# A fused Mamba scan and mixture of experts on one core: the dt product, the D*u term and part of the y and xb work move to other engines, and every job gets a new step

## What was changed

The dt product (job DELTA) was a float32 matmul with 16 rows. Now dt_low is computed three times by a widened x_proj (80 output rows instead of 48), split into a rounded and a rest part, and one f32r matmul over 80 stacked rows gives the product; VectorE has one more subtraction per chunk. The four D*u matmul groups with a diagonal matrix go; ScalarE multiplies u by D in place (4 instructions per chunk), VectorE adds it where it multiplied by silu(z) before, and GpSimd multiplies by silu(z) in an instruction of its own (4 per chunk). Of the 64 y sums of a chunk, 9 go from VectorE to a ScalarE product (`y_part`) and a GpSimd addition; of the 64 xb products, 19 go from GpSimd to ScalarE. `acc` has two buffers and starts from x by a DMA; `xin` has one; `scaled` has four buffers instead of two. Every `Q_...` table has new step numbers.

```diff
-Q_XNT = ((0,), (1,))
-Q_GT = (1,)
-Q_YG = ((2,), (4,), (5,), (7,))
-Q_XC = ((6, 7), (8, 9), (14, 15), (18, 19))
-Q_LOGIT = (10, 11)
-Q_LOGIT_TURN = (20,)
-Q_OUT = ((12, 13, 14), (16, 17, 18), (20, 21, 22), (22, 23, 24))
-Q_Z = ((24, 25), (30, 31), (32, 33), (34, 35))
-MOE_STEPS = [q for q in range(26, 64) if not 30 <= q <= 35]
-Q_MOE = tuple(zip(MOE_STEPS[0::2], MOE_STEPS[1::2]))
-
-MOE_POOL = tuple(range(16))
-MOE_DVE = tuple(i for i in range(16) if i not in MOE_POOL)
-Q_XD = (35, 36, 38, 39)
-Q_BC = (41,)
-Q_DT = ((43,), (45,), (47,), (49,))
-Q_DUT = ((57,), (58,), (59,), (60,))
-
-Q_CONV = (10, 14, 18, 23)
+N_SCALED = 4
+
+
+Q_XNT = ((2,), (3,))
+Q_GT = (2,)
+Q_YG = ((1,), (3,), (6,), (6,))
+Q_XC = ((7, 7), (8, 9), (14, 15), (19, 22))
+Q_LOGIT = (8, 11)
+Q_LOGIT_TURN = (23,)
+Q_OUT = ((11, 12, 13), (10, 15, 15), (17, 17, 18), (21, 23, 23))
+Q_Z = ((26, 26), (28, 30), (31, 33), (33, 33))
+Q_MOE = ((27, 27), (27, 28), (35, 37), (35, 39), (41, 41), (41, 42), (43, 44), (46, 46), (47, 47), (49, 50), (53, 54), (55, 55), (55, 56), (56, 57), (59, 61), (62, 63))
+Q_XD = (34, 35, 37, 39)
+Q_BC = (53,)
+Q_DT = ((42,), (42,), (44,), (49,))
+Q_DUT = ((57,), (58,), (61,), (62,))
+
+
+Q_CONV = (9, 11, 18, 25)
 N_TOP2, N_SHARE = 12, 6
-Q_TOP2 = tuple((21 + i // 2, i % 2) for i in range(N_TOP2))
-Q_E2 = 28
-Q_SHARE = tuple((30 + i // 2, i % 2) for i in range(N_SHARE))
-Q_SILU = 32
-Q_SILU_Z = 39
-Q_MIN = (45, 47, 49, 51)
-Q_SP = (46, 48, 50, 52)
-Q_MAX = (49, 51, 53, 55)
-Q_DTU = (50, 52, 54, 56)
-Q_STATS = (42, 44, 46, 49)
-Q_AGGR = 50
-Q_NORM = 52
-Q_XB0 = 60
+Q_TOP2 = ((23, 0), (23, 1), (24, 0), (24, 1), (25, 0), (25, 1), (26, 0), (26, 1), (27, 0), (27, 1), (28, 0), (28, 1))
+Q_E2 = 32
+Q_SHARE = ((33, 0), (33, 1), (34, 0), (34, 1), (35, 0), (35, 1))
+Q_SILU = 33
+Q_SILU_Z = 37
+Q_MIN = (42, 48, 48, 51)
+Q_SP = (47, 49, 50, 52)
+Q_MAX = (48, 51, 52, 53)
+Q_DTU = (53, 54, 55, 56)
+Q_UD = (58, 61, 61, 62)
+Q_STATS = (31, 33, 37, 42)
+Q_AGGR = 55
+Q_NORM = 57
+Q_XB0 = 58
+
+
+
+Y_POOL = ((1, 3), (3, 1), (4, 2), (4, 3), (5, 1), (8, 3), (10, 0), (11, 1), (14, 1))
+
+
+XB_ACT = ((1, 0), (1, 2), (1, 3), (2, 2), (2, 3), (3, 1), (3, 3), (4, 3), (5, 0), (6, 1), (7, 0), (7, 2), (8, 1), (9, 0), (10, 3), (12, 1), (13, 3), (14, 0), (15, 3))
+
 
 XNT, LOGIT, LOGIT_TURN, XC, XDBL, BC, DELTA, DUT = "xnT", "logit", "logit_turn", "xc", "xd", "bc", "dt", "duT"
 GT, YG, OUT, Z, MOE = "gT", "yg", "out", "z", "moe"
...
-        acc = sb("acc", [P, TB, DM])
-        scaled = sb("scaled", [P, 2, DM])
+        acc = sb("acc", [P, 2, TB, DM])
+        scaled = sb("scaled", [P, N_SCALED, DM])
...
+                (s_xp[0:R, :], x_proj_w[0:R, :]),
+                (s_xp[B0:B0 + NSTATE, :], x_proj_w[R:R + NSTATE, :]),
+                (s_xp[2 * R:3 * R, :], x_proj_w[0:R, :]),
+                (s_xp[C0:C0 + NSTATE, :], x_proj_w[R + NSTATE:XD, :]),
+                (s_xp[LO0:LO0 + R, :], x_proj_w[0:R, :]),
+                (s_dt[:, :, 0:R], dt_proj_w.rearrange("(a p) r -> p a r", p=P)),
+                (s_dt[:, :, 2 * R:3 * R], dt_proj_w.rearrange("(a p) r -> p a r", p=P)),
+                (s_dt[:, :, LO0:LO0 + R], dt_proj_w.rearrange("(a p) r -> p a r", p=P)),
...
             def load(f):
 
+                wait(sp, norm_chain, f.count(N_NORM))
+                sp.dma_start(xin[:], x_v[f.index]).then_inc(x_loaded, 16)
+
+            def start_acc(f):
+
                 for t in range(TB):
-                    if not (f.is_int() and f.index < 2):
-                        wait(sp, *moe_added_at(f.step(-2), t, 0))
-                        apart(sp, passed)
-                sp.dma_start(xin[:, f.part, :, :], x_v[f.index]).then_inc(x_loaded[f.part], 16)
+                    wait(sp, out_stored[t], f.count(16, -16))
+                sp.dma_start(acc[:, f.part, :, :], x_v[f.index]).then_inc(acc_loaded, 16)
...
+            def gate_y(b, t):
+                pool.wait_ge(yd_ready, b.count(TB, t + 1))
+                pool.wait_ge(sz_ready, b.count(1, 1))
+                cols = slice(t * P, (t + 1) * P)
+                pool.tensor_tensor(wide[:, :, cols], wide[:, :, cols], sz[:, :, cols], ALU.mult).then_inc(yg_ready, 1)
+
             def scale_b(ck, n, t):
 
-                if n == 0:
+                if (n, t) in XB_ACT:
+                    return
+                if n == min(m for m in range(NSTATE) if (m, t) not in XB_ACT):
                     pool.wait_ge(duT_ready, ck.count(TB, t + 1))
                     pool.wait_ge(bc_ready, ck.count(1, 1))
                     apart(pool, passed)
-                if t == 0:
+                if t == min(s for s in range(TB) if (n, s) not in XB_ACT):
 
                     wait(pool, x_filled, ck.count(STEPS, DT * (n - 1)))
                     apart(pool, passed)
-                pool.tensor_scalar(xb[:, n % 2, t, :], duT[:, t, :], bc[:, ck.part, t, R + n:R + n + 1],
+                pool.tensor_scalar(xb[:, n % 2, t, :], duT[:, t, :], bc[:, ck.part, t, n:n + 1],
                                    1.0, ALU.mult, ALU.mult).then_inc(xb_ready, 1)
 
+            def add_part(ck, n, t):
+
+                i = TB * n + t
+                pool.wait_ge(*h_taken(ck, i))
+                pool.wait_ge(*y_done(ck, i - TB))
+                pool.tensor_tensor(yT[:, t, :], yT[:, t, :], y_part[:],
+                                   ALU.add).then_inc(y_pooled, 1)
+
...
-                            wait(pool, out_stored[t], ck.count(16))
+                            pool.wait_ge(acc_loaded, ck.count(16, 16))
                         else:
-                            pool.wait_ge(*moe_added_before(ck, i, j))
+                            pool.wait_ge(*(moe_added_at(ck, i, 0) if j else moe_added_at(ck, i - TB, 1)))
                         pool.wait_ge(*moe_scaled_at(ck, i, j))
-                        pool.tensor_tensor(acc[:, t, :], xin[:, ck.part, t, :] if e == 0 else acc[:, t, :],
-                                           scaled[:, j, :], ALU.add).then_inc(moe_added_pool, 1)
+                        pool.tensor_tensor(acc[:, ck.part, t, :], acc[:, ck.part, t, :],
+                                           scaled[:, unit(i, j) % N_SCALED, :], ALU.add).then_inc(moe_added, 1)
...
                     bank = take(f, (XDBL, 0))
-                    act.copy(xdT[:], bank[0:XD, :]).then_inc(xd_ready, 1)
+                    act.copy(xdR[0:XDS, :], bank[0:XDS, :]).then_inc(xd_ready, 1)
+                    act.copy(xdT, bank[0:BCR, :]).then_inc(xd_ready, 1)
                 if q == Q_BC[0] + 1:
...
+            def scale_y(ck, n, t):
+
+                i, part = TB * n + t, Y_POOL.index((n, t))
+                act.wait_ge(h_filled, ck.count(STEPS, i + 1))
+                wait(act, y_pooled, ck.count(len(Y_POOL), part))
+                act.activation(y_part[:], ps_h[t % 2][:], ACT.Identity,
+                               scale=bc[:, ck.part, t, C0 - R + n:C0 - R + n + 1]).then_inc(y_scaled, 1)
+
+            def scale_b(ck, n, t):
+
+                if (n, t) not in XB_ACT:
+                    return
+                act.wait_ge(duT_ready, ck.count(TB, t + 1))
+                act.wait_ge(bc_ready, ck.count(1, 1))
+
+                wait(act, x_filled, ck.count(STEPS, DT * (n - 1)))
+                act.activation(xb[:, n % 2, t, :], duT[:, t, :], ACT.Identity,
+                               scale=bc[:, ck.part, t, n:n + 1]).then_inc(xb_act_ready, 1)
 
             def scale_expert(ck, q):
 
-                for i, j in product(MOE_POOL, range(2)):
+                for i, j in product(range(N_PAIR), range(2)):
                     if q == min(Q_MOE[i][-1] + 1 + j, STEPS - 1):
                         e, t = i // TB * 2 + j, i % TB
-                        if i == MOE_POOL[0] and j == 0:
+                        if i == 0 and j == 0:
                             act.wait_ge(gate_chain, ck.count(N_GATE, N_GATE))
 
-                        if i != MOE_POOL[0]:
-                            act.wait_ge(*moe_added_at(ck, MOE_POOL[MOE_POOL.index(i) - 1], j))
-                        elif not (ck.is_int() and ck.index == 0):
-                            act.wait_ge(*moe_added_at(ck.step(-1), MOE_POOL[-1], j))
+                        wait(act, moe_added, ck.count(N_UNIT, unit(i, j) + 1 - N_SCALED))
                         act.wait_ge(side_filled, side_count(ck, (MOE, i)))
...
                         front(f, q)
+                        if 0 <= q - Q_XB0 < TB:
+                            scale_b(f, 0, q - Q_XB0)
+                        for k in range(DT):
+                            if q == Q_UD[k]:
+
+                                act.wait_ge(du_ready, f.count(DT, DT))
+                                act.activation(u[:, f.part, k, :], u[:, f.part, k, :], ACT.Identity,
+                                               scale=d_col[:, k:k + 1]).then_inc(ud_ready, 1)
...
+                if q == Q_XD[-1] + 1:
+                    bank = ps_f[front_bank(f, (XDBL, 0))]
```

(86 more changed lines are left out.)

105 lines of the change are left out of this document (61 added, 44 removed).

## The computation

```python
xn  = layernorm(x)
xc, z = split((xn @ fc1_w.T + fc1_b) @ in_proj_w.T)            # 512 channels each
u   = silu(causal_conv_4_taps(xc) + conv_b)
dt_low, Bm, Cm = split(u @ x_proj_w.T)                         # 16, 16, 16 columns
dt  = softplus(dt_low @ dt_proj_w.T + dt_proj_b)
h   = exp(dt * A) * h + (dt * u) * Bm                          # 16 states per channel, along the sequence
y   = sum over states of h * Cm, plus u * D
out = ((y * silu(z)) @ out_proj_w.T) @ fc2_w.T + fc2_b
moe = top-2 gates (renormalised) * (xn @ We + be)
return x + out + moe
```

## Where the time went without the edit

| | before |
|---|---|
| median of three runs | 4645.5 us |
| the profiled execution | 4643.32 us |
| its span | 4641.5 us |
| TensorE (PE) busy | 4110.3 us, 89% |
| VectorE (DVE) busy | 4108.8 us, 89% |
| GpSimd (POOL) busy | 3196.3 us, 69% |
| ScalarE (ACT) busy | 2877.6 us, 62% |
| mean granted TensorE clock | 0.967 |

### Profiler output for the unedited kernel

One profiled execution on the slowest core, in us unless ns is written; L12 is line 12 of the kernel. 1 busy time (PEld: TensorE's weight loads), 2 busy tenths in 40 slices (PEclk: granted clock), 3 DMA queues, 4 the chain that ended last, 5 costly groups with the idle time before them and its releaser, 6 DMA issues.

```text
span 4641.5 us, 91115 instructions
## 1 busy us (share of the span) xinstructions
PE 4110.3 (89%) x25756; PEld 3259.2 (70%) x25756; DVE 4108.8 (89%) x5255; ACT 2877.6 (62%) x4790; POOL 3196.3 (69%) x4886
## 2 busy tenths in 40 slices
PE   3898989988899988899888899898998888998988
PEld 2677777777776777777777777777677776777777
DVE  1989889999899998899998999888998989999898
ACT  3666656666666666666666666666666566666664
POOL 3767767677676677676776766776766767767764
PEclk7999999999999999999999999999999999999999
DMA  1000000000000000000000000000000000000000
GB/s 47 6 10 6 8 9 10 10 7 10 7 10 10 11 6 9 8 11 11 6 11 6 11 10 10 7 8 9 10 10 7 10 6 10 10 11 6 8 3 10
DMA packets 43664, 44.82 MB, mean 10 GB/s; under 512 B 6409, under 2 KB 42770, under 8 KB 43074
## 3 DMA queue, kind: packets, MB, share of 16 engines
q1 hardware_dynamic: 43074, 37.96, 2.6%
HBM read 21.17 MB, written 16.78 MB: 8 GB/s over the span
## 4 chain that ended last, share of the span: by engine, by line
PE 51%; DVE 15%; issue 15%; POOL 8%; ACT 6%; DMA 2%; DVEq 1%; SPq 0%; POOLq 0%; ACTq 0%
PE ps_s L1030 14%; PE ps_h L1148 13%; PE ps_x L1138 12%; DVE h L963 8%; PE ps_f L1030 6%; DVE yT L971 5%; POOL acc L622 3%; POOL xb L609 3%; DMA xin<-in_L_attn_x_dram 2%; PE ps_s L1110 2%; ACT dA L766 1%; PE ps_f L1088 1%; ACT sz L808 1%; POOL wide L564 1%; PE ps_s L1107 1%
## 5 line engine op out<-in xcount | busy, mean ns | idle before, releaser
L963 DVE TENSOR_TENSOR_SCAN h<-dA,state,ps_x 128x512 f32<-128x512 f32 x2048 | 2606.0, 1274 | 422.3 <-PE ps_x L1138 246.1
L609 POOL TENSOR_SCALAR xb<-duT,bc 128x512 f32<-128x512 f32 x2048 | 1426.3, 700 | 713.0 <-PE ps_x L1138 687.1
L1138 PE MATMUL ps_x<-ident,xb 128*128 128x128 f32 x8192 | 1278.5, 280 | 246.4 <-POOL xb L609 226.1
L766 ACT ACTIVATE dA<-dt,A 128x512 f32<-128x512 f32 x2048 | 1439.9, 714 | 79.0 <-DVE h L963 49.1
L1148 PE MATMUL ps_h<-ident,h 128*128 128x128 f32 x8192 | 1289.5, 281 | 175.6 <-DVE h L963 169.0
L1138 PEld LDWEIGHTS ps_x<-ident,xb 128*128 128x128 f32 x8192 | 1017.5, 144 | 562.8 <-issue 259.6
L971 DVE SCALAR_TENSOR_TENSOR yT<-ps_h,bc,yT 128x512 f32<-128x512 f32 x1920 | 1394.1, 726 | 1.2 <-PE ps_h L1148 1.0
L1148 PEld LDWEIGHTS ps_h<-ident,h 128*128 128x128 f32 x8192 | 965.3, 144 | 279.3 <-issue 211.3
L1030 PE MATMUL ps_s<-w_exp,xnT 128*128 128x512 f32 x3072 | 992.8, 432 | 31.3 <-DVE acc L936 31.3
L791 ACT ACTIVATE scaled<-ps_s,gates 128x256 f32<-128x256 f32 x1024 | 476.5, 469 | 463.2 <-PE ps_s L1030 248.6
L622 POOL TENSOR_TENSOR acc<-acc,scaled 128x256 f32<-128x256 f32 x896 | 668.9, 747 | 133.4 <-ACT scaled L791 123.0
(11 more groups left out here) (116 smaller groups left out, 3379.0 us busy)
## 6 DMA issues: line engine op xcount, KB each, us to landing
xin<-in_L_attn_x_dram SPq DMA_DIRECT2D x32, 512.0 KB, 3.8
out_dram<-acc SPq DMA_DIRECT2D x128, 128.0 KB, 1.7
xb<-in_L_attn_in_proj_w_dram SPq DMA_DIRECT2D x1, 1024.0 KB
yT<-in_L_ffn_We_dram SPq DMA_DIRECT2D x1, 1024.0 KB
u<-in_L_ffn_We_dram SPq DMA_DIRECT2D x1, 1024.0 KB
xb<-in_L_attn_fc_w_dram SPq DMA_DIRECT2D x2, 256.0 KB
xb<-n_L_attn_out_proj_w_dram SPq DMA_DIRECT2D x1, 512.0 KB
dA<-in_L_attn_x_proj_w_dram SPq DMA_DIRECT2D x1, 96.0 KB
```

Source lines behind the costliest of these rows:

```text
L609: pool.tensor_scalar(xb[:, n % 2, t, :], duT[:, t, :], bc[:, ck.part, t, R + n:R + n + 1], 1.0, ALU.mult, ALU.mult).then_inc(xb_ready, 1)
L766: act.activation(dA[:, k, :], dt[:, ck.part, k, :], ACT.Exp, scale=A[:, k, n:n + 1]).then_inc(dA_ready, 1)
L963: dve.tensor_tensor_scan(h[:, n % 2, k, :], dA[:, k, :], ps_x[q % 2][:], state[:, slot_before(ck), n, k:k + 1], ALU.mult, ALU.add).then_in ...
L1138: last = pe.transpose(ps_x[q % 2][:, t * P:(t + 1) * P], xb[:, n % 2, t, k * P:(k + 1) * P], ident[:])
```

## Measured

Run time went down by 8.1%.

The changed kernel takes 4266.6 us (median of four runs, 4265.25 to 4270.16) against 4645.4 us (median of four), 379 us less: a ratio of 0.9186, 95% interval 0.9171 to 0.9200. The forecast was 4,460 us, 185 us less, with 4,320 us as the low end.

What follows compares the result with a forecast made beforehand. TensorE and VectorE, each busy 89% of the span, were taken as the limit; relief of 180 and 170 us lowers both to some 3,930 us, so 4645 - 175 = 4470; expected 4,460 us, 8 in 10 between 4,320 and 4,590.

Steps and rivals of the forecast that it cites:

- The side: Whole kernel: faster by over 0.2% has a chance of 0.87, within 0.2% 0.03, slower 0.10.
- 4645 - 175: Whole kernel: if all the relief of TensorE and VectorE reaches the end, the time is 4470 us.
- a little more: Whole kernel: new step numbers and the second `acc` buffer may give a little more gain; no size given.
- VectorE's relief: VectorE: loses 288 sums, 209 us; after overlap of about 8% and 20 us for the new subtraction, about 170 us.
- The price of a sum: VectorE: each of the 288 sums taken away costs 726 ns, 209 us together.
- late `dA`: ScalarE: late `dA` and the two-engine y sums take some of the gain back; no size given.
- TensorE's relief: TensorE: D*u groups 136 us and dt product 89 us less, together 225 us, counted at 0.8 as 180 us.
- ScalarE and GpSimd do not become the limit: Receiving engines: ScalarE rises to about 3,620 us, GpSimd to about 3,300 us, against limits of some 3,930 us.
- GpSimd's total: GpSimd: gives 426 us away and receives 416 instructions of 1276 ns, 531 us: about 3,300 us.
- The rival in the prediction: ScalarE delivers `dA`, frees `ps_h` late, or dt chain stalls chunk starts some 8 us: about 4,720 us; slower 0.10.

## Afterwards

### Why the prediction was wrong

The side was right, faster, and the size was not: 379 us measured against 185 us forecast, and 4266.6 us lies below the range of 4,320 to 4,590 us.

1. **The main cause of the outcome is that VectorE's waits went, by the fit of the new step numbers, four `scaled` buffers, earlier first `xb` products and the moved work; the work taken off the two busiest engines is the smaller part.** VectorE was idle 533 us before and 298 us after. With all y sums put back, so that VectorE had the same work as before the change (4101 against 4109 us busy), the kernel still took only 4298 us, 347 us less than before; its idle time was 191 us. With TensorE's old matmuls put back as well, so that neither engine was relieved, it took 4384 us, still 261 us less than before; the two reliefs together were worth 117 us there. The new step numbers with the old work (three tables excepted) took 4581 us, 64 us less than before; the new work and buffers at the old step numbers took 4855 us, 210 us more. Neither half holds the gain.

2. **The step that failed was the sum "4645 - 175".** The prediction took the busy time of TensorE and VectorE as the limit and subtracted some 175 us of work from it, and left the 11% of the span in which each of them stood idle as it was, with "a little more" for the new steps and buffers. That term was the large one. Undone one at a time from the 4298 us of the kernel with the y sums put back: two `scaled` buffers instead of four cost 222 us, the old matmuls 86 us, the old steps of the statistics, of the turn of B and C and of the first `xb` products 82 us, the `xb` products back on GpSimd 75 us. These add up to 465 us, more than the 347 us there are, so they are not shares of a sum; it looks as if several are needed at once for a stretch of steps to run at VectorE's pace. In these four kernels and the 4298 us one VectorE's busy time stays between 4101 and 4116 us, so nearly all of each cost is VectorE's idle time, up to 404 us with two buffers.

3. **VectorE's relief, forecast as 170 us, was worth 31 us.** The price of a sum was right (725 ns against 726 ns, 288 times), and VectorE works 134 us less than with the sums put back; 26 us of the shortfall are its maximum of two tiles, which took longer (101.9 and 128.2 us in all). But its idle time rises by 107 us: the scan's wait for `dA` from ScalarE, which received the y products, goes from 28 to 127 us. How much of that is `dA` coming later and how much the scan asking for it earlier was not separated. The prediction named late `dA` as a thing that takes "some" back; the idle time took four fifths.

4. **TensorE's relief, forecast as 180 us of work, was 136 us of busy time and worth 86 us of time,** with the y sums on VectorE and the new steps in place: TensorE was busy 3961 us with the old matmuls and 3825 us without. This is the relief as a whole, with silu(z) back on VectorE and the products with D and silu(z) off ScalarE and GpSimd, which lightens those two; the dt product and D*u were not tried apart.

5. **That ScalarE and GpSimd do not become the limit was argued from their totals, and these hid the stretch that mattered.** GpSimd's total was forecast well (3,300 us, measured 3306 us); ScalarE's was put at about 3,620 us, where the terms give 3,600 us, and measured 3468 us. In the kernel before, GpSimd was busy 10.62 of 10.80 us at steps 52 to 55 of a chunk, TensorE had 6.47 us of work there, and its transposes waited 4.33 us for `xb`, although GpSimd was busy only 69% of the span. The Trainium skill, "Perfetto Trace Analysis", section Optimization Strategy, says that in some kernels the most-contended engine changes over time; the trace agrees, with TensorE full at steps 36 to 39 (10.54 of 10.54 us) and GpSimd at steps 52 to 55. Moving 19 `xb` products alone did not mend it: that kernel took 4672 us, 27 us more than before, VectorE's wait for `ps_x` was 295 us against 246 us, and of TensorE's 226 us of waiting for `xb` 179 us stayed with GpSimd and 42 us were now for ScalarE.

6. **The rival in the prediction, a slower kernel because ScalarE is late with `dA`, is real but lies at the old steps.** With the new work at the old step numbers the scan waited 414 us for `dA`, 147 us in the kernel before; at step 39 a y product, an `xb` product, two table loads of 1.28 us and a silu of 1.91 us stood ahead of the next `dA`, and the scan waited 6.12 us.

7. **How the buffers act.** With two `scaled` buffers ScalarE waited 321 us in all for GpSimd's additions, a PSUM bank of `ps_s` stayed full, and TensorE waited 1.99 us for it at step 56 before it could make the next `ps_x`, 61.8 us in all. VectorE's scan waited 159 us for `ps_x` and 110 us for `dA`, against 29 and 28 us with four buffers. The Trainium skill, "Perfetto Trace Analysis", section Optimization Strategy, says that consistent bubbles can mean a lack of buffer room; here TensorE's bubble came once a chunk and went with two more buffers of 256 columns. In the kernel with the old work and the new steps the same two buffers saved 43 us.

What stays open: which of the three tables carries the 82 us (the trace points to the first `xb` products: TensorE waits 3.54 us for them at the chunk's last step, 113.6 us in all, which is seen and not tried by itself), how much of the 222 us would be left with step numbers chosen for two buffers, how the moved work would do at the old steps with lists of y sums and `xb` products chosen for those, and the second buffer of `acc`, which was not tried.

### What to carry to other kernels

Where engines run fixed lists joined by semaphores, cut a period into its steps and read each stretch's own full engine and each wait of the pacing engine; averages over the span add up work but say nothing of what the waits are worth. Work moved between engines and the places where it stands are one change: here the moved work with its buffers cost 210 us at the old places, the new places (but for three tables) saved 64 us with the old work, and both saved 379 us. Before work is taken off the pacing engine, look at what the engine that receives it must deliver to it next.

### What the runs showed of the hardware

The granted clock fell after waits of TensorE. In the kernel before, TensorE stood still for 4.33 us, and its next group of four transposes took 1.11 us; steps 52 to 59 show a granted clock of 0.85 and 0.81, a mix of the two levels, 2.4 and 1.2 GHz, while the same steps of the changed kernel show 1.00. Steps 0 to 3, around which TensorE waits 2.99 us before the change and 1.62 and 2.20 us after it, stay low, 0.79 and 0.80. The mean over the span went from 0.967 to 0.983; if the rest was all at half speed, that is (1 - 0.967) x 2 x 4641.5 = 306 us at the lower level before and 145 us after. The worst of the kernels, the new work at the old steps, had 0.940. But the clock does not set the time by itself: with only the 19 `xb` products moved the mean rose from 0.967 to 0.973 and the kernel took 27 us more. Nor does it alone set the busy time of the expert products, which the change left as they were: 992.8 us before, 909.4 us after, and 944.6 us at 0.988 with the old matmuls and y sums put back. The Trainium skill, "TensorE: Matmul & The Clock Gate", Part 1, says that idleness throttles the engine and activity releases it; the trace agrees in direction.

VectorE's maximum of two SBUF tiles took 793 ns on average before and 1002 ns after the change at the same shape. The spread, from the trace after (durations min/median/max in ns):

```profile
L1018 DVE TENSOR_TENSOR dt<-dt,wide x128: 672/877/1745, 103.7 to 4108.5; 128x512 f32<-128x512 f32 x128
L1030 DVE TENSOR_TENSOR wide<-ps_s,u x128: 661/679/692, 249.3 to 4251.6; 128x512 f32<-128x512 f32 x128
```

In the trace after, the 64 maximums that ran for over 0.1 us beside an earlier begun GpSimd instruction with two inputs (33 beside a dt*u product, 31 beside an expert addition) took 878 to 1745 ns, the other 64 took 672 to 876 ns. Which of the two starts first matters: with the same steps and all y sums on VectorE, 63 maximums started just ahead of the dt*u product and took 671 to 819 ns, and it was the product that took 1707 to 1819 ns, against a median of 1283 ns for the 33 in the trace after. The sum of a PSUM and an SBUF tile in the second row does not spread, although 34 of its instructions ran beside a GpSimd instruction with two inputs. The Trainium skill, "GPSIMD Engine Reference", section 8, says that GpSimd shares its SBUF interfaces with VectorE, with contention for VectorE instructions that read two SBUF inputs; the two rows agree, 1745 against 692 ns at most.
